# Head stage of a four-layer graph network: the exponential moves from the end of each ScalarE tick to its start

## The chip, the cores and the metric

One core of a Trainium2 chip runs the whole kernel in one launch. The metric is device microseconds (us) of that core, lower is better. Four compute engines work through their own instruction streams in order and meet at semaphores: TensorE (PE in the profile; PEld is its weight load), VectorE (DVE), ScalarE (ACT) and GpSimd (POOL). SP issues most of the DMAs.

## The reference

64 graphs of 128 nodes and 128 features go through four residual layers, each behind a layer norm and a ReLU. The change lies in the fourth, an attention with 8 heads over the graph's edges:

```python
h = maximum(layernorm(x), 0)
feat = (h @ fc_w + fc_b)                     # per head: 128 x 128
logits = feat @ q_w + q_b + (feat @ k_w + k_b).T
masked = logits + (1 - adj) * -1e9
attn = softmax(leaky_relu(masked, 0.01))     # over the neighbours
out = concat_heads(attn @ feat) @ fp_w + fp_b + h
x = x + sigmoid(out)
```

## The kernel before

The 64 graphs are worked as 16 groups of 4 (`NG`, `GW`), 128 partitions by 512 columns to a tile. Three earlier stages, the normalisation and edge attention, the 5 GRU steps and the graph convolution, fill the span up to about 630 us. The rest is the head stage.

In the head stage the work comes in 128 units `u`, one for each group and head. The order is written out by hand: each engine runs through the same list of ticks `t` (`TICKS`), with `g, h = divmod(t, HEADS)`, and in a tick it does one step for each of several units, later steps for older units. The steps of one unit, with their lines:

- `logits` (TensorE, line 1220), in tick u;
- `mask_max` (VectorE, line 724): adds the mask and finds the row maximum, four parts and four reads of the accumulator, in tick u;
- `leaky` (ScalarE, line 949), in tick u + 1, in place in one of four buffers `X_buf`;
- `shift` (GpSimd, line 411): subtracts the maximum, in tick u + 1;
- `exponent` (ScalarE, line 955), in tick u + 2;
- `sums` and `inverse` (VectorE, lines 708 and 713), in tick u + 3;
- `normalize` (GpSimd, line 418), in tick u + 3, behind that tick's `shift`;
- `probs_T` (TensorE, line 1227): four transposes, in tick u + 5;
- `keep_A` (ScalarE, line 961): copies them from PSUM, in tick u + 5;
- `attend` (TensorE, line 1243), in tick u + 6.

TensorE also makes one chunk of the next group's `values` in each tick (lines 1254 to 1256), which `keep_V` (ScalarE, line 977) copies a tick later; the chunks end with tick 124. Some steps come once in a group, at a fixed h. On ScalarE: `high_kq` (line 938) at h = 3, `apply_e` (line 918, two instructions a tick) at h = 5 and 6 of groups 0 to 12, `tanh` (line 968) at h = 6, `high_hT` (line 930) at h = 7. On VectorE: `stats_e` at h = 1, `low_kq` (line 686) at h = 3, which waits for `high_kq` of the same tick, `shift_e` (line 673) at h = 4, `to_out` (line 733) at h = 5, `to_x4` (line 739) at h = 7, `low_hT` (line 680) at h = 0. On GpSimd: a power at h = 2 and `mask_values` (line 425) at h = 6. The `apply_e` at h = 5 waits until `to_out` of the same tick is done.

In the tiles of the rows, `X_buf` lies in `edges` (units 0 and 1 of every four) and in `gT_all` (units 2 and 3); the results of `exponent`, `normalize` and `keep_A` lie in `edges`; `hT_all` holds the values.

Of the kernel before, what the change touches and what calls it, by code (L numbers as in the profile page):

```python
# [24 lines left out]
UNITS = NG * HEADS  # L25
# [19 lines left out]
def back(eng, sem, value):  # L45

    if isinstance(value, int) and value <= 0:
        return
    eng.wait_ge(sem, value)
# [24 lines left out]
def build(nc, x_in, adj_in, mask_in, w0_in, b0_in, a_in, ab_in, gw_in, wih_in, whh_in, bih_in, bhh_in,  # L74
          w2_in, b2_in, fc_in, fcb_in, qw_in, qb_in, kw_in, kb_in, fp_in, fpb_in, out):
    with ExitStack() as ctx:
# [152 lines left out]
        adj_s, h_s, hT_s, adjT_s, xb_s = work[0], work[1], work[2], work[3], work[4]  # L229

        gate_r, gate_z, pre_n, cand_n, diff, _, new_h = work

        Y_s = [work[k][:, :, :, :].rearrange("p b j e -> p (b j e)")[:, 0:GW * (P + 2)]
# [31 lines left out]
        def X_of(u):  # L265
            return X_buf[u % 4][:, 0:ROWS].rearrange("p (j e) -> p j e", e=P)
# [7 lines left out]
        def chunk_of(t):  # L274

            n = t - VALUES_FROM + HEADS
            return (n // HEADS, n % HEADS) if 0 <= n < UNITS else None

        @block.sync
        def _(sp):  # L280
# [7 lines left out]
            def load_x(g, b, _):  # L288
                if isinstance(g, int) and g < 2:
                    return  # L290
                back(sp, x_ld[b], (g - b) * 8)
                sp.dma_start(x_all[:, g], x_dram[:, g]).then_inc(x_ld[b], 16)

            def load_adj(g, q, _):
                back(sp, a_edges, g - 3)
                back(sp, a_Ta, g - 3)
                sp.dma_start(adj4[:, q], adj_dram[:, g]).then_inc(a_ld[q], 16)
# [470 lines left out]
        def _(act):  # L768
# [142 lines left out]
            def apply_e(g, graphs):  # L911

                b = g % 2
                if graphs[0] == 0:
                    act.wait_ge(le_nmr, g + 1)
                    back(act, e_o, g - 3)
                for j in graphs:
                    last = act.activation(he_ring[g % 4][:, j], x_all[:, g, j], ACT.Relu, bias=nmr_e[:, b, j:j + 1],
                                          scale=rstd_e[:, b, j:j + 1])
                if graphs[-1] == GW - 1:  # L920
                    last.then_inc(le_h, 1)

            def high_hT(g):

                b = g % 2
                act.wait_ge(e_T, g + 1)
                back(act, e_Vk, (g - 1) * HEADS)
                if g < 2:
                    act.wait_ge(e_c, 2)
                act.activation(split[:, b, 0], ps[:, 5 - b], ACT.Copy).then_inc(e_hi, 1)  # L930

            def high_kq(g):

                b = g % 2
                act.wait_ge(e_kq, g + 1)
                if g >= 2:
                    act.wait_ge(e_rows[b], g // 2 * 160)
                act.activation(kq_hi[b], ps[0:KQ, 5 - b], ACT.Identity, bias=ckq[0:KQ, 0:1]).then_inc(e_kqhi, 1)
# [7 lines left out]
            def leaky(u):  # L946

                act.wait_ge(u_X, u + 1)
                act.activation(X_buf[u % 4], X_buf[u % 4], ACT.Prelu, alpha=SLOPE).then_inc(u_Y, 1)  # L949

            def exponent(u):

                act.wait_ge(u_Z, u + 1)
                back(act, u_P, u - 3)
                act.activation(E_u[:, u % 4], X_of(u), ACT.Exp).then_inc(u_E, 1)  # L955

            def keep_A(u):

                act.wait_ge(u_T, u + 1)
                back(act, u_AV, u - 3)  # L960
                act.activation(flat(A_u[:, u % 4]), ps[:, 2 + u % 2], ACT.Copy).then_inc(u_A, 1)  # L961

            def tanh(g):

                b = g % 2
                act.wait_ge(e_o, g + 1)
                back(act, e_x4, g - 1)
                act.activation(t_s[:, b], o_s[:, b], ACT.Tanh, scale=0.5).then_inc(e_th, 1)

            def keep_V(g, c):  # L970

                b = g % 2
                act.wait_ge(e_V, g * HEADS + c + 1)
                if g < 2 and c == 0:
                    act.wait_ge(d_x3, NG // 2 * (g + 1))
                back(act, u_AV, (g - 1) * HEADS)
                act.activation(V[:, b, c // 2, (c % 2) * 512:(c % 2) * 512 + 512], ps[:, 7 - c % 2],
                               ACT.Copy).then_inc(e_Vk, 1)

            for t in TICKS:  # L980
                g, h = divmod(t, HEADS)
                if 0 <= t - 1 < UNITS:
                    leaky(t - 1)
                if 0 <= t - 5 < UNITS:
                    keep_A(t - 5)
                if chunk_of(t - 1):
                    keep_V(*chunk_of(t - 1))
                if h == 7 and 0 <= g + 2 < NG:
                    high_hT(g + 2)
                if h == 3 and 0 <= g + 1 < NG:  # L990
                    high_kq(g + 1)
                if 0 <= t - 2 < UNITS:
                    exponent(t - 2)
                if t in (2, 3):
                    apply_e(2, ((0, 1), (2, 3))[t - 2])
                if h == 5 and 0 <= g < NG - 3:
                    apply_e(g + 3, (0, 1))
                if h == 6 and 0 <= g < NG - 3:
                    apply_e(g + 3, (2, 3))
                if h == 6 and 0 <= g - 1 < NG:  # L1000
                    tanh(g - 1)
# [301 lines left out]
```

## Time and profile before

| what | value |
|---|---|
| median of 3 runs | 985.82 us (985.75 to 986.83) |
| profiled execution | 987.23 us, of which the span is 985.4 us |
| granted TensorE clock, mean | 0.986 |
| TensorE busy | 897.1 us, 91% of the span |
| ScalarE busy | 781.2 us, 79% |
| VectorE busy | 753.2 us, 76% |
| GpSimd busy | 654.7 us, 66% |

The span runs from the first to the last instruction of one execution; the time has the launch around it. Busy shares are means over stages that differ. The recorded length of one instruction is longer than the distance to the next on ScalarE and VectorE, since neighbours overlap; where a pace matters, distances between starts are used.

### The profile page before, as it was taken

How to read it: one execution, taken by the hardware profiler on the slowest of the kernel's cores; microseconds unless marked ns; L12 is line 12 of the kernel's file. 1: busy time of each engine (PE TensorE's matmuls, PEld its weight loads, DVE VectorE, ACT ScalarE, POOL GpSimd, SP SyncE). 2: the span in 40 equal slices, each digit the busy share in tenths (PEclk: the TensorE clock that was granted, in tenths of full speed). 3: DMA queues.
4: the chain of work that ended last, by engine and by line, in shares of the span. 5: the costliest groups of instructions: out<-in, count | busy, mean ns of one | idle time of the engine just before them, and what ended most of it. 6: DMA issues, size and time to landing. Idle time of an engine off the chain costs nothing.

```text
span 985.4 us, 18631 instructions
## 1 busy us (share of the span) xinstructions
PE 897.1 (91%) x5433; PEld 765.0 (78%) x5433; DVE 753.2 (76%) x2717; ACT 781.2 (79%) x1581; POOL 654.7 (66%) x560
## 2 busy tenths in 40 slices
PE   4777689999999999999999967789999999999997
PEld 2766568888888888888888766577777788777896
DVE  4698866666666666666689999888887888888885
ACT  2699787777777777777766569898889988988996
POOL 3377536555555555555566746788788888888896
PEclk9799999999999999999999979999999999999999
DMA  7141000000000000000000022100001100000000
GB/s 204 47 130 51 1 2 1 1 1 1 1 1 1 1 2 1 1 1 1 1 1 22 12 65 76 36 15 26 27 25 40 32 26 25 26 27 26 26 26 23
DMA packets 48138, 25.36 MB, mean 26 GB/s; under 512 B 2851, under 2 KB 47606, under 8 KB 48038
## 3 DMA queue, kind: packets, MB, share of 16 engines
q1 hardware_dynamic: 46768, 23.44, 8.3%
q8 instruction: 45, 0.74, 0.3%
q10 hardware_dynamic: 1078, 0.53, 0.2%
q14 instruction: 55, 0.45, 0.2%
q0 software_dynamic: 192, 0.20, 0.1%
HBM read 18.92 MB, written 4.19 MB: 23 GB/s over the span
## 4 chain that ended last, share of the span: by engine, by line
PE 48%; POOL 21%; DVE 11%; ACT 10%; issue 8%; DMA 1%; SPq 0%; DVEq 0%; POOLq 0%; ACTq 0%
PE ps L1098 11%; PE ps L1100 11%; PE ps L1099 11%; POOL edges L418 10%; PE ps L1151 6%; POOL gT_all L411 6%; POOL edges L411 4%; PE ps L1130 3%; ACT work L780 3%; DVE bn L448 2%; PE ps L1243 1%; ACT work L826 1%; DMA hT_all<-in_L_gnn_w_ih 1%; DVE mv L454 1%; ACT hT_all L907 1%
## 5 line engine op out<-in xcount | busy, mean ns | idle before, releaser
L386 POOL TENSOR_TENSOR work<-hT_all,work 128x512 f32<-128x512 f32 x80 | 120.8, 1510 | 174.1 <-ACT work L872 174.1
L1098 PE MATMUL ps<-split,gru_w 128*128 128x512 f32 x480 | 195.2, 407 | 1.4 <-DVE split L596 1.4
L1100 PE MATMUL ps<-split,gru_w 128*128 128x512 f32 x480 | 188.1, 392 | 0.0
L1099 PE MATMUL ps<-split,gru_w 128*128 128x512 f32 x480 | 187.2, 390 | 0.0
L1243 PE MATMUL ps<-hT_all,edges 128*128 128x128 f32 x1024 | 141.1, 281 | 11.3 <-ACT edges L961 11.1
L1243 PEld LDWEIGHTS ps<-hT_all,edges 128*128 128x128 f32 x1024 | 125.4, 191 | 22.4 <-ACT edges L961 20.0
L418 POOL TENSOR_TENSOR edges<-edges,small 128x512 f32<-128x512 f32 x128 | 134.3, 1050 | 10.8 <-DVE small L713 10.8
L390 POOL TENSOR_TENSOR work<-work 128x512 f32<-128x512 f32 x80 | 129.4, 1618 | 6.3
L708 DVE TENSOR_REDUCE small<-edges 128x4 f32<-128x512 f32 x128 | 86.9, 679 | 40.9 <-ACT edges L955 40.5
L619 DVE SCALAR_TENSOR_TENSOR work<-ps,gate_b,work 128x512 f32<-128x512 f32 x80 | 60.1, 751 | 72.0 <-ACT work L864 71.9
L596 DVE TENSOR_TENSOR split<-hT_all,split 128x512 fp32r<-128x512 f32 x80 | 72.6, 908 | 51.1 <-ACT split L847 51.1
L1100 PEld LDWEIGHTS ps<-split,gru_w 128*128 128x128 f32 x480 | 90.0, 188 | 20.5
L364 POOL TENSOR_TENSOR rstd<-ve,half 128x4 f32<-128x4 f32 x48 | 49.5, 1032 | 83.5 <-DVE ve L458 62.8
L1098 PEld LDWEIGHTS ps<-split,gru_w 128*128 128x128 f32 x480 | 90.2, 188 | 18.7 <-DVE split L596 1.6
L1099 PEld LDWEIGHTS ps<-split,gru_w 128*128 128x128 f32 x480 | 90.5, 189 | 16.4
L872 ACT ACTIVATE work<-work,gate_b 128x512 f32<-128x512 f32 x80 | 57.8, 722 | 55.8 <-DVE work L623 55.8
L864 ACT ACTIVATE work<-ps,gate_b 128x512 f32<-128x512 f32 x80 | 55.1, 689 | 57.9 <-PE ps L1100 57.9
L411 POOL TENSOR_TENSOR edges<-edges 128x512 f32<-128x512 f32 x64 | 66.6, 1040 | 27.2 <-ACT edges L949 24.9
L1227 PEld LDWEIGHTS ps<-ident,edges 128*128 128x128 f32 x512 | 61.3, 140 | 24.9 <-POOL edges L418 12.8
L411 POOL TENSOR_TENSOR gT_all<-gT_all 128x512 f32<-128x512 f32 x64 | 71.1, 1111 | 14.2 <-ACT gT_all L949 11.9
L1227 PE MATMUL ps<-ident,edges 128*128 128x128 f32 x512 | 78.2, 275 | 2.3 <-POOL edges L418 2.1
L961 ACT ACTIVATE edges<-ps 128x512 f32<-128x512 f32 x128 | 75.2, 588 | 3.8 <-PE ps L1227 3.0
(171 smaller groups left out, 2288.8 us busy)
## 6 DMA issues: line engine op xcount, KB each, us to landing
gT_all<-in_adj SPq DMA_DIRECT2D x32, 256.0 KB, 2.9
x_all<-in_x SPq DMA_DIRECT2D x16, 256.0 KB, 3.3
work<-in_adj SPq DMA_DIRECT2D x16, 256.0 KB, 2.8
out_x<-x_all SPq DMA_DIRECT2D x16, 256.0 KB, 2.6
gru_w<-split SPq DMA_DIRECT2D x64, 4.0 KB
gru_w<-gru_w SPq DMA_DIRECT2D x64, 4.0 KB
hT_all<-in_L_gnn_fp_w ACTq DMA_DIRECT2D x1, 512.0 KB, 9.1
hT_all<-in_L_gnn_fc_w SPq DMA_DIRECT2D x1, 512.0 KB, 9.4
```

Of the source, the lines that this page charges most:

```text
L386: pool.tensor_tensor(flat(diff[:, b]), hT_all[:, g], flat(cand_n[:, b]), ALU.subtract).then_inc(c_d, 1)
L390: pool.tensor_tensor(diff[:, b], diff[:, b], gate_z[:, b], ALU.mult).then_inc(c_zd, 1)
L411: pool.tensor_tensor(X_of(u), X_of(u), along(max_of(u)), ALU.subtract).then_inc(u_Z, 1)
L418: pool.tensor_tensor(P_u[:, u % 4], E_u[:, u % 4], along(sm(h, 3)), ALU.mult).then_inc(u_P, 1)
L596: dve.tensor_tensor(split[:, b, 1], hT_all[:, g], split[:, b, 0].bitcast(F32), ALU.subtract).then_inc(c_hsp, 1)
L708: dve.tensor_reduce(sm(u, 2), E_u[:, u % 4], AX.X, ALU.add).then_inc(u_s, 1)
L961: act.activation(flat(A_u[:, u % 4]), ps[:, 2 + u % 2], ACT.Copy).then_inc(u_A, 1)
L1098: pe.matmul(ps[:, bank], hi, split[:, b, src], start=start, stop=False)
L1099: pe.matmul(ps[:, bank], lo, split[:, b, src], start=False, stop=False)
L1100: return pe.matmul(ps[:, bank], hi, split[:, b, src + 1], start=False, stop=stop)
L1227: last = pe.transpose(ps[:, 2 + u % 2, j * P:(j + 1) * P], P_u[:, u % 4, j], ident[:, :])
L1243: last = pe.matmul(ps[:, 4 + b, j * P:(j + 1) * P], A_u[:, u % 4, j], V[:, b, j, h * P:(h + 1) * P], start=False, stop=(h == HEADS - 1), s ...
```

## The change

In ScalarE's loop over the ticks, the call of `exponent(t - 2)` moves from behind `leaky`, `keep_A`, `keep_V`, `high_hT` and `high_kq` to the front of the tick. The same instructions are issued; no other engine's order changes, and no wait or buffer does.

```diff
             for t in TICKS:
                 g, h = divmod(t, HEADS)
+                if 0 <= t - 2 < UNITS:
+                    exponent(t - 2)
                 if 0 <= t - 1 < UNITS:
                     leaky(t - 1)
...
                 if h == 3 and 0 <= g + 1 < NG:
                     high_kq(g + 1)
-                if 0 <= t - 2 < UNITS:
-                    exponent(t - 2)
                 if t in (2, 3):
                     apply_e(2, ((0, 1), (2, 3))[t - 2])
```

The first place is the start of the head stage on ScalarE, ticks 1 and 2: `leaky` (line 949), `keep_V` (line 977), the load of the function table for the exponential, and the first `exponent` (line 955). Before:

```order
L949 ACTIVATE edges<-edges 128x516
L977 ACTIVATE hT_all<-ps 128x512
L949 ACTIVATE edges<-edges 128x516
L977 ACTIVATE hT_all<-ps 128x512
L955 ACT_TABLE_LOAD
L955 ACTIVATE edges<-edges 128x512
L918 ACTIVATE work<-x_all,nmr_e,rstd_e 128x128 x2
```

With the change:

```order
L949 ACTIVATE edges<-edges 128x516
L977 ACTIVATE hT_all<-ps 128x512
L955 ACT_TABLE_LOAD
L955 ACTIVATE edges<-edges 128x512
L949 ACTIVATE edges<-edges 128x516
L977 ACTIVATE hT_all<-ps 128x512
L918 ACTIVATE work<-x_all,nmr_e,rstd_e 128x128 x2
```

The table load and the first exponential now stand ahead of the second `leaky` and its `keep_V`.

The second place is ScalarE in ticks h = 2 and h = 3 of a middle group, where nothing but `high_kq` (line 938) is added to the four steps of a tick. Before:

```order
L949 ACTIVATE edges<-edges 128x516
L961 ACTIVATE edges<-ps 128x512
L977 ACTIVATE hT_all<-ps 128x512
L955 ACTIVATE edges<-edges 128x512
L949 ACTIVATE gT_all<-gT_all 128x516
L961 ACTIVATE edges<-ps 128x512
L977 ACTIVATE hT_all<-ps 128x512
L938 ACTIVATE split<-ps,ckq 40x512
L955 ACTIVATE edges<-edges 128x512
```

With the change:

```order
L955 ACTIVATE edges<-edges 128x512
L949 ACTIVATE edges<-edges 128x516
L961 ACTIVATE edges<-ps 128x512
L977 ACTIVATE hT_all<-ps 128x512
L955 ACTIVATE edges<-edges 128x512
L949 ACTIVATE gT_all<-gT_all 128x516
L961 ACTIVATE edges<-ps 128x512
L977 ACTIVATE hT_all<-ps 128x512
L938 ACTIVATE split<-ps,ckq 40x512
L955 ACTIVATE edges<-gT_all 128x512
```

Before, the exponential that stands ahead of a `leaky` is that of the unit two before it; now it is that of the unit just before it. And one more exponential than before stands ahead of `high_kq`.

## Rows read from the trace of the kernel before

**Rows 1.** Waits, 660 to 960 us: engine, line waited for, total, times, longest.
```profile
DVE small L708 <- ACT edges L955: 35.1, 29, 1.4
...
ACT gT_all L949 <- DVE gT_all L724: 16.5, 12, 1.5
```

**Rows 2.** ScalarE in time, one middle group: start us, length, operation, [idle before <-releaser].
```profile
778.98 0.88 ACT L918 ACTIVATE work<-x_all,nmr_e,rstd_e 128x128 f32<-128x128 f32 x2 [0.95 <-DVE gT_all L733]
...
782.53 0.62 ACT L968 ACTIVATE gT_all<-gT_all 128x512 f32<-128x512 f32 x1
783.05 0.62 ACT L949 ACTIVATE gT_all<-gT_all 128x516 f32<-128x516 f32 x1
...
787.01 0.65 ACT L955 ACTIVATE edges<-gT_all 128x512 f32<-128x512 f32 x1
787.53 0.66 ACT L949 ACTIVATE edges<-edges 128x516 f32<-128x516 f32 x1
...
789.01 0.66 ACT L955 ACTIVATE edges<-gT_all 128x512 f32<-128x512 f32 x1
789.80 0.64 ACT L949 ACTIVATE edges<-edges 128x516 f32<-128x516 f32 x1
...
791.29 0.63 ACT L955 ACTIVATE edges<-edges 128x512 f32<-128x512 f32 x1
793.28 0.63 ACT L949 ACTIVATE gT_all<-gT_all 128x516 f32<-128x516 f32 x1 [1.36 <-DVE gT_all L724]
...
794.78 0.67 ACT L938 ACTIVATE split<-ps,ckq 40x512 fp32r<-40x512 f32 x1
795.35 0.63 ACT L955 ACTIVATE edges<-edges 128x512 f32<-128x512 f32 x1
...
801.01 0.88 ACT L918 ACTIVATE work<-x_all,nmr_e,rstd_e 128x128 f32<-128x128 f32 x2 [0.94 <-DVE gT_all L733]
```

**Rows 3.** VectorE in time, the same group: `to_out` and `to_x4`.
```profile
778.20 0.69 DVE L733 TENSOR_TENSOR gT_all<-ps,work 128x512 f32<-128x512 f32 x1
...
783.59 0.69 DVE L739 SCALAR_TENSOR_TENSOR x_all<-gT_all,x_all 128x512 f32<-128x512 f32 x1
```

**Rows 4.** GpSimd in time, the same group.
```profile
782.58 0.62 POOL L425 TENSOR_SCALAR work<-work 128x512 f32<-128x512 f32 x1
783.76 1.41 POOL L411 TENSOR_TENSOR gT_all<-gT_all 128x512 f32<-128x512 f32 x1 [0.56 <-ACT gT_all L949]
785.13 1.04 POOL L418 TENSOR_TENSOR edges<-edges,small 128x512 f32<-128x512 f32 x1
786.25 1.04 POOL L411 TENSOR_TENSOR gT_all<-gT_all 128x512 f32<-128x512 f32 x1
```

**Rows 5.** TensorE's weight loads in time, the same group: first transpose load of a unit.
```profile
786.22 0.42 PEld L1227 LDWEIGHTS ps<-ident,edges 128*128 128x128 f32 x4 [0.35 <-POOL edges L418]
```

**Rows 6.** ScalarE in time, first group of the head stage.
```profile
635.94 0.58 ACT L977 ACTIVATE hT_all<-ps 128x512 f32<-128x512 f32 x1
...
637.98 1.28 ACT L955 ACT_TABLE_LOAD   x1
639.27 0.63 ACT L955 ACTIVATE edges<-edges 128x512 f32<-128x512 f32 x1
...
646.96 0.88 ACT L918 ACTIVATE work<-x_all,nmr_e,rstd_e 128x128 f32<-128x128 f32 x2
...
662.23 0.67 ACT L938 ACTIVATE split<-ps,ckq 40x512 fp32r<-40x512 f32 x1
```

**Rows 7.** ScalarE in time: `apply_e` in group 12, the last that has one.
```profile
911.20 0.88 ACT L918 ACTIVATE work<-x_all,nmr_e,rstd_e 128x128 f32<-128x128 f32 x2 [0.95 <-DVE gT_all L733]
```

**Rows 8.** TensorE in time, last groups: transposes of probabilities (`probs_T`).
```profile
956.98 0.60 PE L1227 MATMUL ps<-ident,edges 128*128 128x128 f32 x4
...
959.24 0.60 PE L1227 MATMUL ps<-ident,edges 128*128 128x128 f32 x4
...
975.44 0.66 PE L1227 MATMUL ps<-ident,edges 128*128 128x128 f32 x4 [0.44 <-POOL edges L418]
```

## Prediction

> **What bounds the kernel now.** I read the table of waits over the head stage first, then one middle group engine by engine, then the two ends of the stage. The table shows a ring, not one full engine: VectorE waits 35.1 us for exponentials and ScalarE's `leaky` waits 16.5 us for `mask_max` [rows 1]. All earlier stages are untouched, so everything below lies between the first exponential (639.27 us) and the last probabilities.
>
> Group by group the stage has a period of 22.03 us, from one `apply_e` at h = 5 to the next (778.98 to 801.01) [rows 2]. I cut it at `high_kq`:
>
> - From `high_kq` (794.78) to `apply_e` (801.01), 6.23 us. Here ScalarE has 0.94 us to spare [rows 2]. VectorE sets the pace: `low_kq`, two ticks of sums and `mask_max`, `shift_e`, `to_out`, and `apply_e` starts 0.09 us after `to_out` ends (778.20 + 0.69 against 778.98) [rows 2, 3]. Everything in this piece starts from `high_kq`.
> - From `apply_e` (778.98) to `high_kq` (794.78), 15.80 us. Here ScalarE is busy end to end but for two waits. A plain tick takes 2.00 us (787.01 to 789.01) [rows 2]. At h = 2 `leaky` stands 0.79 us behind the exponential where 0.52 is usual (787.01 to 787.53), and at h = 3 it stands 1.99 us behind (791.29 to 793.28), waiting for `mask_max` [rows 2]. That is 0.27 + 1.47 = 1.74 us lost.
>
> In the last groups, which have no `apply_e`, TensorE binds: `probs_T` follows `probs_T` every 2.26 us (956.98 to 959.24) without a wait [rows 8].
>
> **The change, part by part.** It issues nothing new: the same 128 exponentials, no DMA, no other queue touched. What changes is distance. Taken round the ring of ticks, the exponential ahead of a `leaky` is now that of the previous unit instead of the one before it.
>
> *What it removes.* An exponential has until now been followed by the `leaky` that depends on it (through sums and `mask_max` on VectorE) one tick later; now there are two ticks. So the two waits of 1.74 us go: VectorE's extra work at h = 0 and 1 hides in the added tick of 2 us or more. GpSimd's waits for the inverse go too, but they are off this path.
>
> *What it adds.* `leaky`, `shift` on GpSimd and `exponent` of one unit now have to fit into one tick. `shift` starts 0.71 us after `leaky` starts (783.05 to 783.76) and lasts 1.04 us [rows 2, 4]; then comes the hand-over to ScalarE. Between `leaky` and the next exponential ScalarE has `keep_A` and `keep_V`, 1.48 us from start to start (787.53 to 789.01) [rows 2]. The trace of before shows no ScalarE instruction that waits for a `shift`. From the same engine, TensorE's weight load starts 0.05 us behind a `normalize` (785.13 + 1.04 against 786.22) [rows 4, 5]; into ScalarE, the hand-over behind `to_out` is 0.09. A hand-over of nothing is the lower end. I take 0.05, the row with the same producer. Then an exponential starts 0.71 + 1.04 + 0.05 = 1.80 us behind its `leaky`, ScalarE waits 0.32 us in each plain tick, and the tick is 2.32 us.
>
> *Middle groups.* Between `apply_e` and `high_kq` three ticks are plain (into h = 1, 2, 3); in the others `apply_e`, `tanh` or `high_hT` covers the wait. One more exponential, 0.52 us, now stands ahead of `high_kq`. So the piece becomes 15.80 - 1.74 + 0.52 + 3 x 0.32 = 15.54 us. The piece behind `high_kq` stays 6.23, because it is VectorE's own work and starts from `high_kq`; ScalarE's new waits there fit into the 0.94 us. The period falls by 0.26 us. Between groups 1 and 12 there are 11 periods: **-2.9 us**.
>
> *First group.* The table load needs no input, so it can start when `keep_V` of tick 1 lets go (635.94 + 0.48), at 636.42 instead of 637.98 [rows 6]. It takes 1.28 us, and the exponential starts 0.01 us behind it [rows 6]. From 637.70 on I add: `leaky` 0.52 later, the next exponential 1.80 after that, `leaky` 0.52; `keep_V`, `high_kq` and two `apply_e` before the third exponential (1.00, 0.57, 0.77 us), again 0.52, 1.80 and 0.52, then 1.48 to `apply_e`. That gives 647.2 against 646.96 [rows 6]. From there to `high_kq` before took 15.27 us (to 662.23) [rows 6], since this group has no wait of the full size; afterwards 15.54. Together **+0.5 us**.
>
> The Trainium skill, "ScalarE: Activation LUTs", section "What ACT_TABLE_LOAD costs", states about 1283 ns for the load and about 1380 ns more for a drain with each switch. The load's 1.28 us agrees; the row above shows no 1.38 us between load and exponential. By the page's sum the first group would cost 1.4 us more, an estimate, since a `leaky` now stands behind it.
>
> *Last groups.* From `apply_e` of group 12 (911.20) to the transposes of unit 125 (975.44) before took 64.24 us [rows 7, 8]. Afterwards:
>
> - to the `leaky` of the next h = 0: before 787.53 - 2.00 - 778.98 = 6.55 [rows 2], now one exponential more, 7.07;
> - from there to the last `leaky`, 24 ticks: 18 plain ones at 2.32 = 41.76; two with `high_kq` at 2.00 + 0.57 = 2.57 (794.78 to 795.35) [rows 2]; and two pairs at h = 6 and 7. In such a pair `tanh` takes 0.52 us (782.53 to 783.05) [rows 2], and GpSimd does `shift`, `normalize` and `mask_values` (0.62, about 0.7 with its gaps) before the next `shift` [rows 4]. VectorE's `to_x4` now falls beside that `normalize`; a GpSimd instruction beside a `to_x4` that starts 0.17 us before it (783.59) took 1.41 us where 1.04 is usual [rows 3, 4], so I add 0.37. The pair takes 0.71 + 1.00 + 1.37 + 0.70 + 1.09 + 0.52 = 5.39 us. Sum 41.76 + 5.14 + 10.78 = 57.68;
> - behind it `shift` at 0.71, `normalize` of unit 125 at 1.00 more, its transposes 1.09 more: 2.80.
>
> 7.07 + 57.68 + 2.80 = 67.55, **+3.3 us**. The reason in a sentence: ScalarE now needs 2.32 us for what TensorE does in 2.26, and it loses the lead with which it used to enter the drain. Behind unit 125 both kernels are paced by TensorE.
>
> **Sum.** -2.9 + 0.5 + 3.3 = +0.9 us. The profiled execution took 987.23 us (span 985.4), so it would take 988.1; the median of the runs, 985.82, becomes 986.7. Within 0.2% (1.97 us) a measurement of this kernel can't tell it from no change. The hand-over enters in 33 ticks of the middle and 18 of the end: at 0.00 us the sum is 0.9 - 51 x 0.05 = -1.7 (984.1), at 0.09 it is +2.9 (988.7).
>
> **The rivals.**
>
> - *Faster: the new ring is shorter than the records of GpSimd say.* The next GpSimd instruction starts 0.04 us before the recorded end of the one ahead (783.76 + 1.41 against 785.13) [rows 4], so the result may be there by then: a hand-over of -0.04. The tick falls to 2.23, TensorE's 2.26 binds the end: middle 11 x 3 x 0.09 = 3.0 less, end 18 x 0.06 = 1.1 less, start 0.1 less; 0.9 - 4.2 = -3.3, 982.5 us. Against it: TensorE does wait for the recorded end [rows 5]. It decides from about 0.00 down. Chance 0.17.
> - *Slower: the hand-over into ScalarE is the 0.09 us seen behind `to_out`.* 988.7 us; it decides from 0.07 up. For it speaks that this is the only row in which ScalarE is the one that waits for a value; against it, that `apply_e` also reads two small operands and the exponential none. Chance 0.21.
> - *Slower: the middle gains nothing.* The waits for `mask_max` go, but the ring closes elsewhere (an inverse late for `normalize`, so probabilities and `keep_A` late) and the period stays 22.03: 985.8 + 0.9 + 2.9 = 989.6 us. Against it: every input that I followed is there more than 0.8 us early. Chance 0.08.
> - *Slower: the load of the table drains.* The page's rule, as a mechanism of this kernel: the second `leaky` starts 1.4 us later and nothing catches it up, 988.1 us. Against it stands the 0.01 us of [rows 6]. Chance 0.04.
>
> **The numbers.** My forecast, 986.7 us, has a chance of 0.50; its own range is 984.1 to 987.8, hand-overs from 0.00 to 0.07. Same 0.50, faster 0.17, slower 0.33. The range that leaves out a part of the faster rival and the far end of the slower ones is 982.7 to 989.5.
>
> **What the profile afterwards would show.** ScalarE's `leaky` no longer waits for `mask_max`; instead the exponential waits for `shift`, some 0.3 us each in most plain ticks, which then take 2.32 us. `apply_e` still waits about 0.9 us for `to_out`, 6.2 us behind `high_kq`. The period is 21.8 us. In the last two groups TensorE no longer runs without a wait, and the transposes of unit 125 stand about 67.5 us behind the last `apply_e`. The table load lies in the gap behind tick 1. The prediction is wrong if plain ticks take 2.26 us or less, or if the period stays at 22.

## The result and the profile after

The changed kernel takes 977.72 us (median of 7 runs, 976.06 to 980.88) against 985.59 us for the kernel before (7 runs, 982.64 to 986.83): ratio 0.9934, 95% interval 0.992 to 0.9949. That is 7.9 us faster, where 986.7 us was forecast, and below the range. The profiled execution has a span of 975.9 us.

The head stage, from the start of its first `leaky` to the end of the span, took 985.4 - 635.40 = 350.0 us before and takes 975.9 - 632.54 = 343.4 us now: 6.6 of the 9.5 us between the two profiled spans lie there. The other 2.9 us lie ahead of it, where nothing was changed: in the profiled executions of all kernels below, the first `leaky` starts anywhere from 631.9 to 636.1 us. So kernels are compared below by their head stage as well as by their medians.

The waits from 660 to 960 us, columns as in [rows 1]:

```profile
POOL edges L411 <- ACT edges L949: 26.5, 58, 2.1
DVE gru_w L686 <- ACT split L938: 25.0, 14, 2.6
...
DVE x_all L739 <- ACT gT_all L968: 10.8, 12, 0.9
...
ACT edges L955 <- POOL gT_all L411: 9.8, 44, 0.8
...
ACT edges L955 <- POOL edges L411: 5.6, 31, 0.2
...
DVE small L708 <- ACT edges L955: 3.0, 7, 0.5
```

`leaky` no longer waits for `mask_max` (16.5 us in [rows 1]), and VectorE's 35.1 us of waiting for exponentials have shrunk to 3.0. The new waits are the forecast ones: the exponential waits for `shift`, 75 times. VectorE's slack now lies in two places: `low_kq` waits for `high_kq` (25.0 us), and `to_x4` for `tanh` (10.8 us), for which it did not wait before.

ScalarE in one middle group, which answers to [rows 2]:

```profile
771.64 0.88 ACT L918 ACTIVATE work<-x_all,nmr_e,rstd_e 128x128 f32<-128x128 f32 x2 [0.24 <-DVE gT_all L733]
...
778.71 0.64 ACT L949 ACTIVATE gT_all<-gT_all 128x516 f32<-128x516 f32 x1
...
780.50 0.63 ACT L955 ACTIVATE edges<-gT_all 128x512 f32<-128x512 f32 x1 [0.18 <-POOL gT_all L411]
781.03 0.62 ACT L949 ACTIVATE edges<-edges 128x516 f32<-128x516 f32 x1
...
783.34 0.62 ACT L949 ACTIVATE edges<-edges 128x516 f32<-128x516 f32 x1
...
787.13 0.68 ACT L938 ACTIVATE split<-ps,ckq 40x512 fp32r<-40x512 f32 x1
788.09 0.63 ACT L955 ACTIVATE edges<-gT_all 128x512 f32<-128x512 f32 x1 [0.28 <-POOL gT_all L411]
...
792.76 0.88 ACT L918 ACTIVATE work<-x_all,nmr_e,rstd_e 128x128 f32<-128x128 f32 x2 [0.24 <-DVE gT_all L733]
```

Read from `leaky` to `leaky`, a plain tick takes 2.32 and 2.31 us. From `apply_e` (771.64) to `high_kq` (787.13) it is 15.49 us; before 15.80, forecast 15.54. But from `high_kq` to the next `apply_e` (792.76) it is 5.63 us, where 6.23 was to stay; and `apply_e` waits 0.24 us for `to_out`, no longer 0.94. The period is 21.12 us instead of 22.03.

So VectorE became faster between `high_kq` and `to_out`, although nothing on VectorE was changed. One instruction accounts for it. VectorE and GpSimd in the kernel before, around `shift_e` (line 673) at h = 4, followed by the sums:

```profile
797.58 1.04 POOL L418 TENSOR_TENSOR edges<-edges,small 128x512 f32<-128x512 f32 x1
...
797.83 0.80 DVE L673 SCALAR_TENSOR_TENSOR nmr_e<-mv_e,rstd_e 128x4 f32<-128x4 f32 x1
798.56 0.67 DVE L708 TENSOR_REDUCE small<-edges 128x4 f32<-128x512 f32 x1
```

The same place in the changed kernel:

```profile
789.32 1.04 POOL L411 TENSOR_TENSOR gT_all<-gT_all 128x512 f32<-128x512 f32 x1 [0.27 <-ACT gT_all L949]
...
790.17 0.20 DVE L673 SCALAR_TENSOR_TENSOR nmr_e<-mv_e,rstd_e 128x4 f32<-128x4 f32 x1
790.30 0.67 DVE L708 TENSOR_REDUCE small<-edges 128x4 f32<-128x512 f32 x1
790.32 1.04 POOL L418 TENSOR_TENSOR edges<-edges,small 128x512 f32<-128x512 f32 x1
```

`shift_e` works on four numbers per partition. Before it took 0.80 us and ended at 797.83 + 0.80 = 798.63, with the `normalize` beside it (797.58 + 1.04 = 798.62). Now it takes 0.20 us and ends at 790.37, with the `shift` beside it (789.32 + 1.04 = 790.36). The 0.60 us between is the whole change of this piece. The theory to test was that a small VectorE instruction with two inputs in SBUF, started while a GpSimd instruction runs, ends only when that one does. No semaphore stands behind this: in the program `shift_e` waits for the power of h = 2 and for an earlier `apply_e`, and for neither `normalize` nor `shift`. The move did not touch `shift_e`; it moved GpSimd's `normalize` away from it, by waits on ScalarE.

One group is an exception: its period is 22.11 us, 1.0 above the others. VectorE and GpSimd there:

```profile
746.56 0.29 DVE L724 CUSTOM_DVE_ANT_0 edges<-ps,work 128x128 f32<-128x128 f32 x1 [0.17 <-issue]
...
747.08 1.04 POOL L418 TENSOR_TENSOR edges<-edges,small 128x512 f32<-128x512 f32 x1
...
747.20 0.94 DVE L673 SCALAR_TENSOR_TENSOR nmr_e<-mv_e,rstd_e 128x4 f32<-128x4 f32 x1
```

In this group `shift_e` comes 0.12 us behind the start of `normalize` instead of 0.15 us ahead of it, and takes 0.94 us, again to its end (748.14 against 748.12). VectorE is late there: the second part of `mask_max` starts 0.47 us behind the first (746.09 to 746.56), where 0.22 is usual (789.32 to 789.54). What held it back the profile does not show.

The first group, on ScalarE, which answers to [rows 6]:

```profile
633.08 0.58 ACT L977 ACTIVATE hT_all<-ps 128x512 f32<-128x512 f32 x1
633.68 1.28 ACT L955 ACT_TABLE_LOAD   x1
634.97 0.63 ACT L955 ACTIVATE edges<-edges 128x512 f32<-128x512 f32 x1
...
644.46 0.87 ACT L918 ACTIVATE work<-x_all,nmr_e,rstd_e 128x128 f32<-128x128 f32 x2
...
659.43 0.67 ACT L938 ACTIVATE split<-ps,ckq 40x512 fp32r<-40x512 f32 x1
```

The table load stands in the gap behind the first `keep_V`, as forecast, and the exponential 0.01 us behind the load. From the first `leaky` to `apply_e` at h = 5 it is 644.46 - 632.54 = 11.92 us against 646.96 - 635.40 = 11.56 before, and from there to `high_kq` 14.97 against 15.27 [rows 6].

The last groups begin with this `apply_e` of group 12 on ScalarE, which answers to [rows 7]:

```profile
898.37 0.88 ACT L918 ACTIVATE work<-x_all,nmr_e,rstd_e 128x128 f32<-128x128 f32 x2 [0.24 <-DVE gT_all L733]
```

TensorE's transposes of probabilities at their end, which answer to [rows 8]:

```profile
954.56 0.60 PE L1227 MATMUL ps<-ident,edges 128*128 128x128 f32 x4
956.58 0.66 PE L1227 MATMUL ps<-ident,edges 128*128 128x128 f32 x4 [0.24 <-POOL edges L418]
...
965.92 0.66 PE L1227 MATMUL ps<-ident,edges 128*128 128x128 f32 x4 [0.47 <-POOL edges L418]
```

From `apply_e` to the transposes of unit 125 it is 965.92 - 898.37 = 67.55 us, the forecast number; before it was 64.24. Up to about 955 us TensorE still runs nearly without a wait, later than forecast; the waits then come in the last ticks.

### The profile page after: what moved, and what is told of

Read it like the earlier page. It is cut to its first block, busy times and chain, and to the rows that moved or that the text cites. A ratio compares the mean times of both kernels' runs of the same rounds, so it can differ in the third digit from the quotient of the medians.

```text
span 975.9 us, 18631 instructions
## 1 busy us (share of the span) xinstructions
PE 891.5 (91%) x5433; PEld 766.8 (79%) x5433; DVE 750.6 (77%) x2717; ACT 785.0 (80%) x1581; POOL 649.8 (67%) x560
## 4 chain that ended last, share of the span: by engine, by line
PE 45%; POOL 25%; issue 11%; DVE 10%; ACT 8%; DMA 1%; SPq 0%; POOLq 0%; DVEq 0%; ACTq 0%
POOL edges L418 13%; PE ps L1098 11%; PE ps L1100 11%; PE ps L1099 11%; POOL gT_all L411 7%; PE ps L1151 6%; POOL edges L411 4%; PE ps L1130 3%; ACT work L780 3%; DVE bn L448 2%; ACT work L826 1%; DMA hT_all<-in_L_gnn_w_ih 1%; DVE mv L454 1%; POOL work L425 1%; DVE gT_all L583 1%
## 5 line engine op out<-in xcount | busy, mean ns | idle before, releaser
L1099 PEld LDWEIGHTS ps<-split,gru_w 128*128 128x128 f32 x480 | 90.5, 189 | 16.5
L411 POOL TENSOR_TENSOR gT_all<-gT_all 128x512 f32<-128x512 f32 x64 | 67.3, 1052 | 20.3 <-ACT gT_all L949 20.0
L1227 PEld LDWEIGHTS ps<-ident,edges 128*128 128x128 f32 x512 | 63.4, 140 | 18.7 <-POOL edges L418 3.6
```

The source lines that it names most:

```text
L411: pool.tensor_tensor(X_of(u), X_of(u), along(max_of(u)), ALU.subtract).then_inc(u_Z, 1)
L1099: pe.matmul(ps[:, bank], lo, split[:, b, src], start=False, stop=False)
L1227: last = pe.transpose(ps[:, 2 + u % 2, j * P:(j + 1) * P], P_u[:, u % 4, j], ident[:, :])
```

## The experiments

In the tables, "head" is the stage as defined above, "piece" the time from `high_kq` to the `apply_e` behind it in a usual group, and "period" that of a usual group. The kernels of one table line were timed against the kernel before on the same chip.

| kernel | median us | before us | ratio, 95% interval | head us | piece us | period us |
|---|---|---|---|---|---|---|
| before (profile) | - | - | - | 350.0 | 6.23 | 22.03 |
| after_again | 978.96 | 984.83 | 0.9926 (0.9907 to 0.9944) | 343.3 | 5.63 | 21.12 |
| b_shift_h3 | 978.68 | 984.83 | 0.9934 (0.9918 to 0.9951) | 343.8 | 5.70 | 21.50 |
| a_shift_h3 | 976.90 | 984.83 | 0.9921 (0.99 to 0.9942) | 343.2 | 5.66 | 21.15 |
| a_until_g13 | 976.42 | 984.83 | 0.9906 (0.9889 to 0.9924) | 340.4 | 5.63 | 21.12 |
| b_from_g13 | 987.30 | 984.75 | 1.0023 (1.0012 to 1.0034) | 353.4 | 6.23 | 22.04 |
| best | 974.13 | 984.75 | 0.9888 (0.987 to 0.9905) | 340.3 | 5.66 | 21.15 |
| a_extra_stt | 978.49 | 984.75 | 0.9937 (0.9915 to 0.9958) | 343.7 | 5.70 | 21.19 |
| a_extra_recip | 977.25 | 984.75 | 0.9917 (0.9897 to 0.9937) | 343.7 | 5.70 | 21.19 |
| a_r3_ahead | 988.78 | 984.52 | 1.0037 (1.0022 to 1.0052) | 354.5 | 6.63 | 22.13 |
| a_r6_ahead | 990.73 | 984.52 | 1.0057 (1.004 to 1.0075) | 354.8 | 6.63 | 22.13 |
| a_r3_behind | 978.90 | 984.52 | 0.9939 (0.9917 to 0.9961) | 344.9 | 5.82 | 21.32 |
| a_r6_behind | 982.38 | 984.52 | 0.9982 (0.9968 to 0.9996) | 348.4 | 6.02 | 21.51 |

**after_again: the changed kernel once more, without an edit.**

> The changed kernel once more, on the chip of the next three, so that all are compared there. About 977.7 us, 8 us below the kernel before; if a part of the first difference came from earlier stages that differ from run to run, the head stage alone (6.6 us less in the profiles) and so a ratio of 0.993.

The head stage is 343.3 us again, with the same pieces, and the same single group of 22.11 us: so that group's extra microsecond recurs with the program.

**b_shift_h3: the kernel before, with `shift_e` alone moved.** On VectorE it goes from h = 4 to h = 3, ahead of `low_kq`; ScalarE keeps the old order.

```diff
+                if h == 3 and 0 <= g < NG - 3:
+                    shift_e(g + 3)
                 if h == 3 and 0 <= g + 1 < NG:
                     low_kq(g + 1)
...
-                if h == 4 and 0 <= g < NG - 3:
-                    shift_e(g + 3)
```

> The kernel before, its exponential left last; only VectorE's shift_e moves, from h = 4 (behind low_kq) to h = 3, ahead of low_kq, where VectorE stands idle. Theory 1 (VectorE's small shift_e is held by the GpSimd instruction beside it, and that hold lies in the piece from high_kq to apply_e, which sets the period): shift_e took 0.73 us from start to start there, so the piece falls from 6.23 to 5.50 us, the period from 22.03 to 21.3, and 12 periods give 8.8 us: 977 us, though no exponential is moved. Rival (the piece is shorter because exponentials come a unit earlier, and shift_e's length is a by-product): the old order keeps its ring, the period stays near 22, 984 to 986 us.

VectorE and GpSimd in a middle group of this kernel (`high_kq` starts at 788.81):

```profile
788.46 1.04 POOL L411 TENSOR_TENSOR gT_all<-gT_all 128x512 f32<-128x512 f32 x1
...
788.88 0.64 DVE L673 SCALAR_TENSOR_TENSOR nmr_e<-mv_e,rstd_e 128x4 f32<-128x4 f32 x1
...
789.52 0.74 DVE L686 SCALAR_TENSOR_TENSOR gru_w<-ps,ckq,split 40x512 fp32r<-40x512 f32 x1
```

`shift_e` is held here too, up to the end of `shift` (789.50), but in time that VectorE would have spent waiting for `high_kq`: `low_kq` starts 0.71 us behind `high_kq`, as in the changed kernel (787.84 - 787.13). The piece falls to 5.70 and the head stage by 6.2 us, with the exponential where it was. Expected were 5.50 and 8.8 us: in the old order the `sums` at 792.04 still wait for an exponential, which ends at 792.01. The old order plus this one move has the ratio of the whole change, 0.9934.

**a_shift_h3: the changed kernel with the same edit.**

> The changed kernel with the same move of shift_e. Theory 1: behind high_kq only its 0.13 us (start to start) are left to gain: piece 5.50, period 20.99, 1.6 us less than the changed kernel, some 976 us. Rival: no difference from the changed kernel. If both orders come out alike with shift_e moved (977 and 976), the move of the exponential has nearly no worth of its own in the middle groups beyond its 0.3 us a group, which the last groups take back.

Missed in the piece, 5.66 where 5.50 was expected. VectorE and GpSimd in a middle group (`high_kq` starts at 786.72):

```profile
786.60 1.04 POOL L411 TENSOR_TENSOR gT_all<-gT_all 128x512 f32<-128x512 f32 x1
786.67 0.99 DVE L673 SCALAR_TENSOR_TENSOR nmr_e<-mv_e,rstd_e 128x4 f32<-128x4 f32 x1 [0.92 <-POOL rstd_e L403]
...
787.58 0.73 DVE L686 SCALAR_TENSOR_TENSOR gru_w<-ps,ckq,split 40x512 fp32r<-40x512 f32 x1
```

`shift_e` waits for its power on GpSimd (10.9 us in all 12 such waits), starts 0.07 us into the `shift` that follows the power, and is held for 0.99 us, to its end (787.66 against 787.64). So `low_kq` starts 0.86 us behind `high_kq` instead of 0.71. The head stage stays at 343.2. The four kernels form a square: old order 350.0, old order with `shift_e` moved 343.8, new order 343.4, both 343.2. What the change gains net and what the move of `shift_e` gains are nearly the same 6 us, and they don't add.

**a_until_g13: the exponential first only in groups below 13. b_from_g13: the reverse, only from group 13 on.**

```diff
-                if 0 <= t - 2 < UNITS:
+                if g < NG - 3 and 0 <= t - 2 < UNITS:
                     exponent(t - 2)
...
+                if g >= NG - 3 and 0 <= t - 2 < UNITS:
+                    exponent(t - 2)
```

> The changed order only up to group 12; from group 13 on the exponential is last in its tick again. Theory (in the last groups the ring leaky, shift, exponent at 2.31 us a tick is slower than TensorE's 2.26 and ScalarE loses its lead): the stretch from the last apply_e to the transposes of unit 125 falls from 67.55 back to about 64.2 us, 3.3 us less than the changed kernel, 974.4 us. Rival (the loss there is that of a group's late start, not of the order): within 1 us of the changed kernel.

> The kernel before with the exponential first only from group 13 on. Theory: only the loss of the last groups, +3.3 us against the kernel before, 989 us; the stretch from the last apply_e to the transposes of unit 125 is 67.5 us against 64.2. Rival: no change.

The head stage falls by 3.0 us in the one (340.4 against 343.4) and grows by 3.4 in the other (353.4 against 350.0). From `apply_e` of group 12 to the transposes of unit 125 it is 64.54 and 67.60 us, that is, the order of these groups alone decides between [rows 7, 8] and the changed kernel. The term of the last groups is shown from both sides.

**best: both findings together,** the exponential first below group 13 and `shift_e` at h = 3 (the two edits above).

> Exponential first up to group 12, last from group 13 on, and shift_e at h = 3 ahead of low_kq. If the three effects add: 977.7 - 3.3 - 1.6 = 972.8 us. If shift_e was the whole gain and the rest cancels, about 974.

974.13 us, the fastest kernel here. Its head stage equals that of a_until_g13, whose interval overlaps; that the move of `shift_e` adds anything in the new order is not shown.

**a_extra_stt and a_extra_recip: one small instruction more behind `shift_e`,** whose result nobody uses: with two inputs in the one kernel (the same kind as `shift_e`), with one input in the other.

```diff
                     shift_e(g + 3)
+                    k = (g + 3) % 2
+                    dve.scalar_tensor_tensor(bn_e[:, k, :, 0], mv_e[:, k, :, 0], -1.0, rstd_e[:, k], ALU.mult, ALU.mult)
```

and in its place `dve.reciprocal(bn_e[:, k, :, 0], mv_e[:, k, :, 0])`.

> The changed kernel with one more instruction of shift_e's form (two small inputs from SBUF, 128 x 4) right behind shift_e, into a tile that nobody reads: work added, no result changed. Theory 1 (held until the GpSimd instruction that runs ends): it starts as a normalize starts (0.05 us into it) and takes about 1.0 us instead of 0.13; the piece from high_kq to apply_e grows from 5.63 to 6.6 us, the period to about 22.1, +12 us: 989 to 990 us. Rival (a small instruction costs its 0.13 us): the 0.24 us that ScalarE waits for to_out grow to 0.37, +1.6 us, 979 us.

> The same place and tile, but a reciprocal, which reads one small input (128 x 4). Theory 1 in its narrow form (only instructions that read two inputs from SBUF, or read and write through the shared interface, are held; the reciprocals of the kernel take 0.18 us everywhere): 0.12 us a group, +1.5 us, 979 us. Theory 1 in a wide form (every VectorE instruction on SBUF is held while GpSimd runs): +12 us, as the other.

The first missed: 12 us more were expected, and both kernels came out alike. VectorE and GpSimd in a_extra_stt:

```profile
793.36 0.21 DVE L673 SCALAR_TENSOR_TENSOR nmr_e<-mv_e,rstd_e 128x4 f32<-128x4 f32 x1
793.49 0.15 DVE L762 SCALAR_TENSOR_TENSOR bn_e<-mv_e,rstd_e 128x4 f32<-128x4 f32 x1
793.51 1.04 POOL L418 TENSOR_TENSOR edges<-edges,small 128x512 f32<-128x512 f32 x1
```

The added instruction starts 0.02 us before `normalize` does, and takes 0.15 us. Either the theory was wrong, or the instruction had come a moment too early. This test could not tell; the next four were built so that they can.

**a_r3_ahead, a_r6_ahead, a_r3_behind, a_r6_behind: the same added work, in two places.** Three or six one-input reciprocals, whose results nobody uses, stand ahead of `shift_e` or behind it.

```diff
                 if h == 4 and 0 <= g < NG - 3:
+                    k = (g + 3) % 2
+                    for i in range(3):
+                        dve.reciprocal(bn_e[:, k, :, i], mv_e[:, k, :, 0])
                     shift_e(g + 3)
```

> The changed kernel with three reciprocals of 128x4 (0.12 us each from start to start, as the inverse of 789.20 to 789.32) ahead of shift_e at h = 4; their results are used by nobody. Hold theory (a VectorE instruction with two SBUF inputs that starts in the middle of a GpSimd instruction ends only with it): shift_e starts at about 790.53 instead of 790.17, some 0.2 us into the normalize that runs from 790.32 to 791.36, and lasts 0.83 us, to its end. All behind it comes 1.0 us later: high_kq to apply_e 6.63 us instead of 5.63, period 22.1, head stage about +11.5 us (12 groups), some 989.5 us. Rival (the short shift_e was short for another reason, and added work costs its own length): shift_e stays at 0.20 us, the piece is 5.99, head stage +4.3 us, some 982.5 us.

> The same with six reciprocals ahead of shift_e. Hold theory: shift_e starts at about 790.89, lasts only 0.47 us, and ends with the same normalize at 791.36; so the piece is again 6.63 and the time that of three ahead, although twice the work was added: head stage +11.5 us, some 989.5 us. Rival: 0.72 us more a group, piece 6.35, head stage +8.6 us, some 987 us, and 4.3 us above three ahead.

> The same three reciprocals behind shift_e, ahead of the sums. Hold theory: shift_e stays where it was, 0.20 us, and reciprocals read one input and are not held; the piece is 5.63 + 0.36 = 5.99, head stage at most +4.3 us, some 982.5 us, 7 us below three ahead. Rival: the same time as three ahead.

> The same six reciprocals behind shift_e. Hold theory: piece 5.63 + 0.72 = 6.35, shift_e 0.20 us, head stage at most +8.6 us, some 987 us, 3 us below six ahead and 4 above three behind. Rival: the same time as six ahead.

VectorE and GpSimd with three ahead:

```profile
798.00 0.30 DVE L762 RECIPROCAL bn_e<-mv_e 128x4 f32<-128x4 f32 x3
798.15 1.04 POOL L418 TENSOR_TENSOR edges<-edges,small 128x512 f32<-128x512 f32 x1
798.22 0.99 DVE L673 SCALAR_TENSOR_TENSOR nmr_e<-mv_e,rstd_e 128x4 f32<-128x4 f32 x1
...
799.13 0.67 DVE L708 TENSOR_REDUCE small<-edges 128x4 f32<-128x512 f32 x1
```

With six ahead:

```profile
773.25 0.49 DVE L762 RECIPROCAL bn_e<-mv_e 128x4 f32<-128x4 f32 x6
773.39 1.04 POOL L418 TENSOR_TENSOR edges<-edges,small 128x512 f32<-128x512 f32 x1
...
773.65 0.80 DVE L673 SCALAR_TENSOR_TENSOR nmr_e<-mv_e,rstd_e 128x4 f32<-128x4 f32 x1
774.37 0.67 DVE L708 TENSOR_REDUCE small<-edges 128x4 f32<-128x512 f32 x1
```

With three behind:

```profile
789.98 0.20 DVE L673 SCALAR_TENSOR_TENSOR nmr_e<-mv_e,rstd_e 128x4 f32<-128x4 f32 x1
790.10 0.29 DVE L763 RECIPROCAL bn_e<-mv_e 128x4 f32<-128x4 f32 x3
790.12 1.04 POOL L418 TENSOR_TENSOR edges<-edges,small 128x512 f32<-128x512 f32 x1
...
790.31 0.65 DVE L708 TENSOR_REDUCE small<-edges 128x4 f32<-128x512 f32 x1
```

Three ahead let `shift_e` start 0.07 us into `normalize`: it takes 0.99 us and ends at 799.21, `normalize` at 799.19. Six ahead let it start 0.26 us into it: it takes 0.80 us and ends at 774.45, `normalize` at 774.43. The start of `shift_e` moved, its end did not, and so twice the work gives the same piece, 6.63 us, and the same head stage (354.5 and 354.8). Behind `shift_e` the same reciprocals cost 0.19 and 0.39 us a group where 0.36 and 0.72 were expected, as they take some 0.07 us each from start to start (0.40 us for six, 773.25 to 773.65), not 0.12. Place alone, with equal work, is worth 354.5 - 344.9 = 9.6 us of the head stage and 988.78 - 978.90 = 9.9 us of the median. The rival, by which added work costs its own length wherever it stands, is out. The reciprocals themselves, with one input, run beside `normalize` and are not held.

In a_r6_behind one group has a piece of 7.03 us. Its VectorE and GpSimd:

```profile
791.36 1.04 POOL L418 TENSOR_TENSOR edges<-edges,small 128x512 f32<-128x512 f32 x1
...
791.38 1.04 DVE L673 SCALAR_TENSOR_TENSOR nmr_e<-mv_e,rstd_e 128x4 f32<-128x4 f32 x1
```

0.02 us behind the start of `normalize` costs the whole 1.04 us, and 0.02 us ahead of it (a_extra_stt) costs nothing: this pair explains the earlier miss.

## Why the prediction was wrong

- **The step that failed** is the sentence "The piece behind `high_kq` stays 6.23, because it is VectorE's own work and starts from `high_kq`". It starts from `high_kq`, but 0.60 us of it were not VectorE's own work: `shift_e` stood there for GpSimd. The piece became 5.63. Eleven periods times 0.60 are 6.6 us, and the first group has it once more. The row of `shift_e`, 0.80 us for 128x4 beside 0.18 for a reciprocal of the same size, was in the trace of before and was not asked why. The Trainium skill, "Advanced Engine Details and Errata", section "GPSIMD Details", states that GpSimd shares a read and a write interface with VectorE, and that this conflicts with VectorE instructions in a 2-port perf mode or with two SBUF inputs. The rows of `shift_e` and of the reciprocals agree; that the shared interface is the cause rests on the page, since no run tells it from another cause that would end with the GpSimd instruction.
- **Middle groups, first piece.** Forecast 15.54, measured 15.49: right. The waits of 1.74 us went, one exponential came, and three plain ticks are 0.31 us longer (2.31 less 2.00), waiting for `shift`. The middle was to give 2.9 us and gave 9.4, from 242.74 to 233.31 us: 11 x 0.60 = 6.6 by `shift_e`, 11 x 0.31 = 3.4 by this piece, and 0.4 by which the periods of before stood above 22.03 in sum, less 1.0 for the held group.
- **The hand-over** from GpSimd to ScalarE was taken as 0.05 us. The rows give 780.50 less the end of `shift`, 779.43 + 1.04 = 780.47: 0.03. The plain tick, forecast 2.32, is 2.31 to 2.32.
- **First group.** +0.5 was forecast, -0.5 measured (from the first `leaky` to `apply_e` of the next group 32.52 against 33.06 us). The start came 0.12 us later than forecast (+0.36 against +0.24): the table load began 0.60 us behind the start of `keep_V` (633.08 to 633.68), where 0.48 was taken. From there to `high_kq` 15.54 was forecast and 14.97 measured: this group has no `tanh`, 0.52 us, which was left out of the count. The rest of the 1.0 us is its own `shift_e`, 0.60, less the late start.
- **Last groups.** +3.3 forecast, +3.31 measured, and confirmed by a_until_g13 and b_from_g13. The terms hold too: 7.07 us to the `leaky` of h = 0, as forecast; 57.70 for the 24 ticks against 57.68; 2.78 behind them against 2.80. One stood in the wrong place: beside `to_x4` it is the `shift` that takes longer (1.36 us at 942.63), and not the `normalize`.
- **The rivals.** None of them is what happened. The time came out faster, but not by the faster rival: the tick did not fall to 2.23. "The middle gains nothing" and "the table drains" are both refuted by the rows above, the hand-over of 0.09 us by the 0.03. Nor did either of the two signs named for a wrong prediction come: the plain tick is 2.31 us, and the period fell below 22. What was missing from the list was a rival by which an engine that nobody edits runs faster because the phase of another has moved.

In sum, with 0.60 us a group for `shift_e` in 12 groups (7.2 us less) and 1.0 back for the held group, the forecast of +0.9 us becomes -5.3; what is missing to the measured -6.6 is, but for rounding, the first group (0.57 by the piece without `tanh`, less its 0.12 later start), the 0.4 of before's periods, and 0.05 us in each of 11 periods.

## What to carry to other kernels

A small instruction that takes several times what its size needs may hide a wait that the profile does not list: look for what ends at the same moment on another engine. Such a wait depends on phase, so a change of order on a third engine can give or take a microsecond at each occurrence. Better than hitting the gap is to put the instruction where its engine would wait anyway: `shift_e` ahead of `low_kq` gave the gain with the old order, and there 0.64 us of hold cost nothing. The gap has to be wide enough: in the new order, at the same place, 0.99 us of hold delayed `low_kq` by 0.15 us.

## What the hardware showed that was not expected

- The hold is sharp. `shift_e` is 0.15 us long by itself (its twin in a_extra_stt). It took 0.20 when it began 0.85 us into a `shift` of 1.04 us, 0.80 when it began 0.25 or 0.26 us into a `normalize`, 0.99 at 0.07 and 1.04 at 0.02, each time to within 0.02 us of the other's end; the twin, 0.02 us before the start, took 0.15.
- Two inputs are not the whole condition. Line 666, a `tensor_scalar` with one input, is held as well. In the kernel before:

```profile
790.51 1.04 POOL L411 TENSOR_TENSOR edges<-edges 128x512 f32<-128x512 f32 x1 [0.21 <-ACT edges L949]
...
791.00 0.58 DVE L666 TENSOR_SCALAR ve_e<-mv_e 128x4 f32<-128x4 f32 x1
```

  It ends at 791.58, the `shift` at 791.55; with no GpSimd instruction beside it, it took 0.17 us (at 634.31). What sets it apart from the reciprocals no run tested.
- The gain of this change rests on 0.15 us, the distance from `shift_e` (790.17) to the next `normalize` (790.32). Three reciprocals ahead of it, 0.22 us (798.00 to 798.22), used this up and made the kernel slower than before, 988.78 against 984.52 us.
- `to_x4`, which also has two inputs in SBUF, went the other way: mean 765 ns before, 1062 ns now (14 each, 660 to 960 us). Before, it started 0.17 us ahead of a `shift`, and that `shift` took 1.41 us instead of 1.04 [rows 3, 4]. Now it starts 0.08 us behind `mask_values` (796.96 against 796.88) and takes 1.08 us itself. In both orders the one that started later took longer. No run moved it, and what it costs is open.
